# A graph network on one core: exp weights in PSUM, eight tile sums added in one operation

## The chip, the cores and the metric

The kernel runs on one core of a Trainium2 chip. The metric is the device time of one execution in microseconds (us). The engines of the core work side by side, each through its own queue of instructions: TensorE (PE; its weight loads are shown as PEld), VectorE (DVE), ScalarE (ACT), GpSimd (POOL) and SyncE (SP), which here only starts transfers. They wait for each other on semaphores. SBUF is the core's working memory; PSUM is the memory into which TensorE's matmuls write and add up.

## The reference

Four graph layers follow each other on 5,000 nodes of 128 features: a mean over neighbours, an edge network ("mlp"), an attention layer run twice with 16 heads ("gat"), and an attention layer with 2 heads ("dot"). There are 85,000 edges, sorted by their target. The attention layers are softmax passes; one of them, shortened:

```python
e = jax.nn.leaky_relu(al_s[src] + al_d[dst], NEG_SLOPE)
m = jax.ops.segment_max(e, dst, num_segments=N)
ex = jnp.exp(e - m[dst])
denom = jax.ops.segment_sum(ex, dst, num_segments=N)
alpha = ex / (denom[dst] + 1e-16)
msg = xh[src] * alpha[:, :, None]
out = jax.ops.segment_sum(msg, dst, num_segments=N)
```

In the dot layer the logit is the product of a query and a key, summed over 64 features for each of 2 heads.

## The kernel before, in words

**Tiles, steps, groups.** The targets are cut into 40 blocks of 128 nodes, the edges into 665 tiles of 128. A tile whose targets lie in two blocks is worked on once for each block; with this there are 704 steps (`STEPS`), in 88 groups (`NG`) of 8 (`G`). A group's source rows and one-hot matrices go through a ring of 4 buffers (`RING`). The program runs a sum pass, an mlp pass, two gat passes and a dot pass over all groups, with a phase over the nodes between them. The change is in the three passes that `softmax_pass` writes (L1210 on), and in the setup.

**A group in a softmax pass.** POOL gathers the 8 tiles' source rows from a table in memory with eight indirect transfers, `DMA_INDIRECT` (L1014, in `fetch_groups`); it begins a group when `values` of the group four before it is done. SP loads the one-hot matrices `Ob` and `Ot` (one the transpose of the other) and the segment starts `first`. Then, by semaphore name:

- `toedge` (PE, L1288): the targets' terms go to the edges, three matmuls a step. In the gat passes ACT has put the blocks' terms into `stageD` before (`stage`, L1234); in the dot pass PE takes them from `nodeQ` at blocks that it picks by eight registers.
- `prod` and `logit` (DVE), `logitT` (PE, a transpose), `segmax` (DVE, L1354, a scan along the edges), `segT` (PE, L1300, the transpose back), `lastmax` (DVE, L1362 to L1366, in three parts).
- `maxima` (PE, L1310) puts each tile's maxima at its nodes; PE tells this by `nmax`. `pen`, `tmax` and `max` (DVE, L1370 to L1405) carry them on along the steps: `newM2` is the last of them. `maxedge` (PE, L1318) takes the maxima back to the edges.
- `below` (DVE, L1410 and L1413): logit less maximum; `bound` tells it. `weight` (ACT, L1272): the exp of it, into columns of `V`. `values` (DVE, L1418): the gathered rows times the weight, into the other columns of `V`.
- `onehot32` (ACT, L1240) widens the one-hot. `sums` (PE, L1327): for each of the 8 steps one matmul, in two passes, of the one-hot with `V`, into a place of its own of `psA` (PSUM), 144 columns in gat and 130 in dot.
- `scale` (DVE, L1427) multiplies the accumulator `acc` of the group's first block by what the maximum has risen (`rescale`, ACT, L1266). The eight `added` (DVE, L1438) add one step's sums each to the block of `acc` that a register picks, one behind the other, each waiting for the one before.

**The order around the change.** Each engine's turns are written out by hand and run in software pipeline; `p` is a turn's group, and a turn works on groups before and after it too:

- ACT: `rescale(p)`, in gat `stage(p+2)`, `flags(p+1)` (L1244 to L1247: three small copies), `weight(p)`, in gat `note(p)` (L1261: eight small copies), `onehot32(p)`.
- PE: `maxima(p)`, in gat `toedge(p+1)`, `logitT(p+1)`, `maxedge(p)`, `segT(p+1)`, in dot `toedge(p+2)`, `sums(p-1)`.
- DVE: in gat `pen(p)`, `prod(p+1)`, `tmax(p)`, `logit(p+1)`, `max(p)`; in dot `prod(p+1)` and `logit(p+1)` first; then `scale(p-2)`, `segmax(p+1)`, the eight adds of p-2, `below(p)`, `lastmax(p+1)`, `values(p)`.

`loaded` reads a step's blocks or places from a table into registers of one engine (L184). In the sum and mlp passes, PE already adds up the sums at places picked by register (tables `blk` and `blk_rel`), after it has cleared them by matmuls with zeros (L1046), and DVE adds the eight places in one operation (L1055).

Of the kernel before, what the change touches and what calls it, by code (L numbers as in the profile page):

```python
# [12 lines left out]
P = 128  # L13
# [52 lines left out]
def program(nc, x, src, dst, w0, b0, w_edge, w_node, b_node, w1, as1, ad1, b1, w2, as2, ad2, b2,  # L66
# [14 lines left out]
    DH = D + HEADS1  # L81
    assert D == P and NB % G == 0 and REST and NG * G == STEPS and NG % RING == 0
# [11 lines left out]
    with ctx:  # L94
        def sb(name, shape, dt=F32):
            return ctx.enter_context(nc.sbuf_tensor(name, shape, dt))
# [19 lines left out]
        blk_rel = sb("blk_rel", [1, SP_], I32)  # L116
        ident = sb("ident", [P, P])
# [62 lines left out]
        def loaded(eng, which, table, g, n, most, of=None):  # L180
            if (eng.engine, which) not in reg_sets:
# [8 lines left out]
            maxedge, belowed, bound, weight, values, sums, scaled, added = credited = [  # L190
# [4 lines left out]
                    "weight", "values", "sums", "scaled", "added")]  # L195
        noted.per = added.per = G
# [123 lines left out]
        with nc.Block() as block:  # L320
            @block.vector
            def _(eng):
# [60 lines left out]
                do(eng.tensor_tensor, rel_g, blk_g, blk_g[:, :, 0:1].to_broadcast([1, SP_ // G, G]), ALU.subtract)  # L383
                do(eng.tensor_copy, row[0][:, 0:SP_], blk[:, :])
# [664 lines left out]
        def add_group(eng, p, w):  # L1049

            b = loaded(eng, "block", blk, p.g, 1, NB - 1, G)
            a = acc[:, bass.ds(b[0], G), 0:w]
            eng.wait_ge(*sums(p.g))
            eng.wait_ge(*added(p.g - 1))
            eng.tensor_tensor(a, a, psA[:, :, 0:w], ALU.add).then_inc(added.sem, G)  # L1055
# [154 lines left out]
        def softmax_pass(kind, table, h):  # L1210
# [8 lines left out]
            dst_logits = psD[:, :, :].rearrange("p g e -> p (g e)")[:, 0:HG].rearrange("p (g h) -> p g h", g=G)  # L1219

# [46 lines left out]

            def act_weight(eng, p):
                eng.wait_ge(*bound(p.g))
                eng.wait_ge(*sums(p.g - 2))  # L1270
                v = V[:, p.q, :, 0:VW].rearrange("p g (h c) -> p g h c", h=h)
                eng.activation(v[:, :, :, C:C + 1], by_head(below[:, p.q, 0:HG]).unsqueeze(3), ACT.Exp).then_inc(weight.sem, 1)  # L1272
# [48 lines left out]
            def pe_sums(eng, p):  # L1321
                eng.wait_ge(*values(p.g))
                eng.wait_ge(*onehot32(p.g))
                for j in range(G):
                    if j % 2 == 0:
                        eng.wait_ge(*added(p.g - 1, j + 1))
                    ins = eng.matmul(psA[:, j, 0:VW], O[:, p.q, j, :], V[:, p.q, j, 0:VW], start=True, stop=True)  # L1327
                ins.then_inc(sums.sem, 1)
# [86 lines left out]
            def dve_values(eng, p):  # L1415
                eng.wait_ge(*weight(p.g))
                v = V[:, p.q, :, 0:VW].rearrange("p g (h c) -> p g h c", h=h)
                eng.tensor_tensor(v[:, :, :, 0:C], heads(GT[:, p.k, :, f0:f0 + D], h),  # L1418
                                  v[:, :, :, C:C + 1].to_broadcast([P, G, h, C]), ALU.mult).then_inc(values.sem, 1)

            def dve_scale(eng, p):

                b = loaded(eng, "blocks", blk, p.g, G, NB - 1)
                a = at_block(acc, b[0], VW).rearrange("p (h c) -> p h c", h=h)
                eng.wait_ge(*rescale(p.g))
                eng.wait_ge(*added(p.g - 1))
                eng.tensor_tensor(a, a, wide(resc[:, p.q, 0:h], C + 1), ALU.mult).then_inc(scaled.sem, 1)  # L1427
                return b

            def dve_add(eng, p, b):  # L1430

                eng.wait_ge(*sums(p.g))
                eng.wait_ge(*scaled(p.g))
                for j in range(G):
                    a = at_block(acc, b[j], VW)
                    if j:
                        eng.wait_ge(*added(p.g, j - 1))
                    eng.tensor_tensor(a, a, psA[:, j, 0:VW], ALU.add).then_inc(added.sem, 1)  # L1438

            with nc.Block() as block:  # L1440
# [14 lines left out]
                @block.scalar  # L1455
                def _(eng):
                    def turn(p):
                        if p.has(RING):
                            copy_index(eng, p.plus(RING))
                        if p.has(0):  # L1460
                            act_rescale(eng, p)
                        if gat and p.has(2):
                            act_stage(eng, p.plus(2))
                        if p.has(1):
                            act_flags(eng, p.plus(1))
                        if p.has(0):
                            act_weight(eng, p)
                            if gat:
                                act_note(eng, p)
                            act_onehot32(eng, p)  # L1470
                    sweep(eng, NG, turn, early=RING)
# [21 lines left out]
                def _(eng):  # L1493
# [4 lines left out]
                    def turn(p):  # L1498
# [19 lines left out]
                        if p.has(-2):  # L1518
                            b = dve_scale(eng, p.plus(-2))
                        if p.has(1):  # L1520
                            dve_segmax(eng, p.plus(1))
                        if p.has(-2):
                            dve_add(eng, p.plus(-2), b)
# [9 lines left out]
                   maxedge, belowed, bound, weight, values, sums, scaled, added, *([staged, noted] if gat else [])), NG)  # L1533
# [45 lines left out]
```

## Time and profile before

| what | value |
|---|---|
| time, median of 3 runs | 7053.19 us (7041.78 to 7060.45) |
| the profiled execution's own time | 7045.52 us |
| its span | 7043.7 us |
| PE busy | 3393.4 us (48%) |
| DVE busy | 3048.6 us (43%) |
| ACT busy | 1651.8 us (23%) |
| POOL busy | 3345.8 us (48%) |
| mean granted TensorE clock | 0.598 of full speed |

The profile is of one execution. Its times are microseconds from the span's start, those of one instruction nanoseconds. Engines are busy only with instructions that do work; "issue" ahead of an instruction is idle time for which the profile shows no wait, "remote" a wait ended by something that the profile can't name by an instruction. Rows on an engine with a "q" behind its name are of its sequencer, which loads registers and issues. L12 is line 12 of the kernel. Matmuls are pipelined, and their ends are modelled. The idle time of an engine that is not on the path to the end costs nothing.

### The profile page before, as it was taken

What the parts mean: (1) busy time and instruction counts of PE and PEld (TensorE: products, weight loads), DVE (VectorE), ACT (ScalarE), POOL (GpSimd) and SP (SyncE); (2) the same over time, 40 slices, a digit from 0 to 9 for tenths busy, and PEclk for the clock granted to TensorE, in tenths of its full rate; (3) what the DMA queues carried; (4) which work ended last, traced back from release to release, by engine and by line L of the source; (5) the groups of instructions that cost most, each with busy time, mean ns of one, the idle gap of its engine ahead of it and who ended that gap; (6) DMA issues with size and microseconds to landing.
All of it is one profiled execution on the core that took longest, in us unless ns stands there. A gap on an engine that the chain in (4) does not pass through costs nothing. (4 is left out here: it accounts for less than half of the span.)

```text
span 7043.7 us, 118318 instructions
## 1 busy us (share of the span) xinstructions
PE 3393.4 (48%) x30932; PEld 2801.0 (40%) x30933; DVE 3048.6 (43%) x8646; ACT 1651.8 (23%) x5862; POOL 3345.8 (48%) x3550
## 2 busy tenths in 40 slices
PE   1444444455555553444444444544445445555554
PEld 1333333344444443443434333434444344444443
DVE  3221213311111144555555655555555845555556
ACT  1111112211111133333333333333333211111110
POOL 2666663355555505454545334544444044444442
PEclk9565556555655555555555555555555666666666
DMA  4233232222222203222322122222222133333332
GB/s 107 88 89 89 89 89 62 61 77 78 77 78 78 77 24 84 75 79 75 80 75 80 48 77 75 80 75 80 76 78 67 54 96 103 102 102 101 102 103 74
DMA packets 331557, 564.01 MB, mean 80 GB/s; under 512 B 79101, under 2 KB 149773, under 8 KB 331438
## 3 DMA queue, kind: packets, MB, share of 16 engines
q0 software_dynamic: 124288, 289.37, 15.8%
q1 hardware_dynamic: 207170, 273.48, 12.7%
q8 instruction: 43, 0.70, 0.0%
q14 instruction: 56, 0.46, 0.0%
HBM read 490.38 MB, written 72.84 MB: 80 GB/s over the span
## 5 line engine op out<-in xcount | busy, mean ns | idle before, releaser
L1014 POOL DMA_INDIRECT GT<-table,srcI x3520 | 3331.5, 946 | 3574.8 <-DVE V L1418 1411.0
L1327 PE MATMUL psA<-V,O 128*128 128x144 f32 (+1 forms) x4224 | 1019.7, 421 | 174.6 <-issue 109.7
L1327 PEld LDWEIGHTS psA<-V,O 128*128 128x128 f32 x4224 | 909.5, 305 | 279.7 <-issue 165.3
L1438 DVE TENSOR_TENSOR acc<-acc,psA 128x144 f32 (+1 forms) x2112 | 625.2, 296 | 504.1 <-issue 259.8
L1055 DVE TENSOR_TENSOR acc<-acc,psA 128x1032 f32 (+1 forms) x176 | 215.6, 1225 | 1117.6 <-remote 790.9
L1318 PE MATMUL psS<-newM,Ot 128*128 128x16 bf16 (+1 forms) x6336 | 212.2, 175 | 689.2 <-issue 394.8
L1310 PE MATMUL psS<-lastmax,Ob 128*128 128x17 bf16 (+1 forms) x6336 | 207.9, 172 | 657.5 <-DVE lastmax L1366 644.5
L1203 PE MATMUL psA<-V,O 128*128 128x128 f32 x1408 | 366.1, 402 | 317.4 <-issue 316.4
L1318 PEld LDWEIGHTS psS<-newM,Ot 128*128 128x128 bf16 x6336 | 189.0, 104 | 757.4 <-issue 443.3
L1310 PEld LDWEIGHTS psS<-lastmax,Ob 128*128 128x128 bf16 x6336 | 195.1, 102 | 706.9 <-issue 705.0
L1046 PE MATMUL psA<-zerob 1*128 1x258 bf16 (+1 forms) x704 | 152.3, 355 | 652.6 <-issue 371.0
L1203 PEld LDWEIGHTS psA<-V,O 128*128 128x128 f32 x1408 | 303.4, 295 | 380.7 <-issue 380.2
L1179 DVE TENSOR_TENSOR prod<-psD,GT 128x1024 f32<-128x1024 f32 x88 | 107.8, 1225 | 732.0 <-remote 634.0
L1272 ACT ACTIVATE V<-below 128x128 f32<-128x128 f32 (+1 forms) x264 | 96.2, 364 | 1385.7 <-DVE below L1413 1340.2
L1261 ACT COPY nodeM<-newM 128x16 f32 x1408 | 307.6, 218 | 350.4 <-ACT nodeM L1261 231.4
L1288 PE MATMUL psD<-nodeQ,Ot 128*128 x2112 | 286.5, 288 | 138.6 <-issue 132.3
L1046 PEld LDWEIGHTS psA<-zerob 1*128 1x128 bf16 x704 | 64.9, 112 | 703.8 <-issue 686.9
L1266 ACT ACTIVATE resc<-diff 128x16 f32<-128x16 f32 (+1 forms) x264 | 55.9, 212 | 1155.0 <-DVE acc L1427 544.7
L1418 DVE TENSOR_TENSOR V<-GT,V 128x1024 f32<-128x1024 f32 x264 | 321.9, 1219 | 2.2 <-ACT V L1272 2.2
L1410 DVE TENSOR_TENSOR below<-lg,psS 128x128 f32<-128x128 f32 (+1 forms) x264 | 65.3, 247 | 589.9 <-remote 588.2
L1134 PE MATMUL psA<-GT,O 128*128 128x129 f32 x1408 | 311.4, 410 | 0.0
L1134 PEld LDWEIGHTS psA<-GT,O 128*128 128x128 f32 x1408 | 288.0, 312 | 30.0 <-issue 30.0
(219 smaller groups left out, 5181.7 us busy)
## 6 DMA issues: line engine op xcount, KB each, us to landing
Ob<-onehots SPq DMA_DIRECT2D x352, 256.0 KB
Ot<-onehots_turned SPq DMA_DIRECT2D x352, 256.0 KB
GT<-table,srcI POOLq DMA_INDIRECT x3520
onehots<-Ob SPq DMA_DIRECT2D x88, 256.0 KB
onehots_turned<-Ot SPq DMA_DIRECT2D x88, 256.0 KB
first<-first_dram SPq DMA_DIRECT2D x176, 64.0 KB
first_dram<-GT SPq DMA_DIRECT2D x18, 384.0 KB, 5.1
table<-GT SPq DMA_DIRECT2D x40, 144.0 KB, 1.9
```

The lines of the kernel that those rows point to most:

```text
L1014: eng.indirect_dma_start(out=GT[:, p.k, j, 0:table.shape[1]], out_offset=None, in_=table, in_offset=bass.IndirectOffsetOnAxis(ap=srcI[:, p ...
L1046: eng.matmul(psA[:, a:a + 2, 0:w], zerob[0:1, 0:P], zerob[0:1, 0:2 * w], start=True, stop=False, skip_group_check=True)
L1055: eng.tensor_tensor(a, a, psA[:, :, 0:w], ALU.add).then_inc(added.sem, G)
L1134: ins = eng.matmul(to, O[:, p.q, j, :], GT[:, p.k, j, 0:w], start=False, stop=j == G - 1, skip_group_check=True)
L1203: ins = eng.matmul(to, O[:, p.q, j, :], V[:, p.q, j, 0:D], start=False, stop=j == G - 1, skip_group_check=True)
L1261: eng.copy(at_block(nodeM, b[j], h), by_step(newM[:, p.q, 0:HG])[:, :, j]).then_inc(noted.sem, 1)
L1288: ins = eng.matmul(to, Ot[:, p.k, j, :], of, start=part == 0, stop=part == 2)
L1310: ins = eng.matmul(maxima[:, j, :], Ob[:, p.k, j, :], part, start=n == 0, stop=n == 2)
L1318: ins = eng.matmul(edge_max[:, j, :], Ot[:, p.k, j, :], part, start=n == 0, stop=n == 2)
L1327: ins = eng.matmul(psA[:, j, 0:VW], O[:, p.q, j, :], V[:, p.q, j, 0:VW], start=True, stop=True)
L1418: eng.tensor_tensor(v[:, :, :, 0:C], heads(GT[:, p.k, :, f0:f0 + D], h), v[:, :, :, C:C + 1].to_broadcast([P, G, h, C]), ALU.mult).then_in ...
L1438: eng.tensor_tensor(a, a, psA[:, j, 0:VW], ALU.add).then_inc(added.sem, 1)
```

## The change

- The weights are computed twice by ACT: first into PSUM (`factors`, in the fourth bank of `psA`, told by `factor`), where `values` reads them, then, as before, into the columns of `V` for the sums (`weight`).
- `psA`'s first three banks hold nine places, three to a bank at a stride of 170 columns. `sums` adds each step's matmul up at the place of its block, picked by one of eight registers that PE loads from a new table `blk_off`. ACT clears the nine places for each group in one copy (`emptied`, `act_empty`), after the add of the group before; its turn has it between `flags(p+1)` and `weight(p)`, for group p-1.
- DVE loads one register for a group, scales, waits for the sums, and adds all nine places to nine blocks of `acc` in one operation; all of this now stands ahead of `segmax(p+1)`. `added` counts one for a group.
- The setup computes `blk_off` by six DVE operations on 768 elements.

```diff
+    PLACES, STRIDE, BANK = 9, 170, 512
...
+                do(eng.tensor_copy, row[0][:, 0:SP_], blk_rel[:, :])
+                do(eng.tensor_scalar, row[1][:, 0:SP_], row[0][:, 0:SP_], 3.0, float(BANK - 3 * STRIDE), ALU.is_ge, ALU.mult)
+                do(eng.scalar_tensor_tensor, out=row[1][:, 0:SP_], in0=row[0][:, 0:SP_], scalar=float(STRIDE),
+                   in1=row[1][:, 0:SP_], op0=ALU.mult, op1=ALU.add)
+                do(eng.tensor_scalar, row[0][:, 0:SP_], row[0][:, 0:SP_], 6.0, float(BANK - 3 * STRIDE), ALU.is_ge, ALU.mult)
+                do(eng.tensor_tensor, row[1][:, 0:SP_], row[1][:, 0:SP_], row[0][:, 0:SP_], ALU.add)
+                do(eng.tensor_copy, blk_off[:, :], row[1][:, 0:SP_])
...
+            factors = flatA[:, 3 * BANK:3 * BANK + HG].rearrange("p (g h) -> p g h", g=G)
+            places = flatA[:, 0:3 * BANK].rearrange("p (m e) -> p m e", e=BANK)[:, :, 0:3 * STRIDE]\
+                .rearrange("p m (n w) -> p m n w", w=STRIDE)[:, :, :, 0:VW]
...
+            def act_empty(eng, p):
+
+                eng.wait_ge(*added(p.g - 1))
+                apart(eng)
+                eng.copy(places, consts[:, 0:1, :].unsqueeze(1).to_broadcast([P, 3, 3, VW])).then_inc(emptied.sem, 1)
+
             def act_weight(eng, p):
+
                 eng.wait_ge(*bound(p.g))
+                eng.wait_ge(*values(p.g - 1))
+                eng.activation(factors, by_head(below[:, p.q, 0:HG]), ACT.Exp).then_inc(factor.sem, 1)
                 eng.wait_ge(*sums(p.g - 2))
...
             def pe_sums(eng, p):
+                off = loaded(eng, "places", blk_off, p.g, G, 2 * BANK + STRIDE)
                 eng.wait_ge(*values(p.g))
+                eng.wait_ge(*weight(p.g))
                 eng.wait_ge(*onehot32(p.g))
+                eng.wait_ge(*emptied(p.g))
+                apart(eng)
                 for j in range(G):
-                    if j % 2 == 0:
-                        eng.wait_ge(*added(p.g - 1, j + 1))
-                    ins = eng.matmul(psA[:, j, 0:VW], O[:, p.q, j, :], V[:, p.q, j, 0:VW], start=True, stop=True)
+                    ins = eng.matmul(flatA[:, bass.ds(off[j], VW)], O[:, p.q, j, :], V[:, p.q, j, 0:VW], start=False,
+                                     stop=j == G - 1, skip_group_check=True)
                 ins.then_inc(sums.sem, 1)
...
             def dve_values(eng, p):
-                eng.wait_ge(*weight(p.g))
+                eng.wait_ge(*factor(p.g))
+                eng.wait_ge(*sums(p.g - 2))
                 v = V[:, p.q, :, 0:VW].rearrange("p g (h c) -> p g h c", h=h)
-                eng.tensor_tensor(v[:, :, :, 0:C], heads(GT[:, p.k, :, f0:f0 + D], h),
-                                  v[:, :, :, C:C + 1].to_broadcast([P, G, h, C]), ALU.mult).then_inc(values.sem, 1)
-
-            def dve_scale(eng, p):
-
-                b = loaded(eng, "blocks", blk, p.g, G, NB - 1)
+                eng.tensor_tensor(v[:, :, :, 0:C], heads(GT[:, p.k, :, f0:f0 + D], h), wide(factors, C), ALU.mult)\
+                   .then_inc(values.sem, 1)
+
+            def dve_add(eng, p):
+
+                b = loaded(eng, "block", blk, p.g, 1, NB - 1, G)
                 a = at_block(acc, b[0], VW).rearrange("p (h c) -> p h c", h=h)
                 eng.wait_ge(*rescale(p.g))
                 eng.wait_ge(*added(p.g - 1))
                 eng.tensor_tensor(a, a, wide(resc[:, p.q, 0:h], C + 1), ALU.mult).then_inc(scaled.sem, 1)
-                return b
-
-            def dve_add(eng, p, b):
-
                 eng.wait_ge(*sums(p.g))
                 eng.wait_ge(*scaled(p.g))
-                for j in range(G):
-                    a = at_block(acc, b[j], VW)
-                    if j:
-                        eng.wait_ge(*added(p.g, j - 1))
-                    eng.tensor_tensor(a, a, psA[:, j, 0:VW], ALU.add).then_inc(added.sem, 1)
+                to = acc[:, bass.ds(b[0], PLACES), 0:VW].rearrange("p (m n) w -> p m n w", n=3)
+                eng.tensor_tensor(to, to, places, ALU.add).then_inc(added.sem, 1)
...
                             act_flags(eng, p.plus(1))
+                        if p.has(-1):
+                            act_empty(eng, p.plus(-1))
                         if p.has(0):
                             act_weight(eng, p)
...
                         if p.has(-2):
-                            b = dve_scale(eng, p.plus(-2))
+                            dve_add(eng, p.plus(-2))
                         if p.has(1):
                             dve_segmax(eng, p.plus(1))
-                        if p.has(-2):
-                            dve_add(eng, p.plus(-2), b)
                         if p.has(0):
                             dve_below(eng, p)
```

## Rows read from the trace of the kernel before

**Rows 1.** Windows, gat pass: busy us (instructions) by engine, PE clock, DMA share, GB/s.

```profile
2720.00:3950.00 1230.00, 599.95 (x7242) 497.18 (x7242) 657.19 (x2098) 411.82 (x1857) 612.86 (x648) 0.56 0.29 78
```

**Rows 2.** Source view, L1418: count, ns least/median/most, first and last start; gat, dot.

```profile
L1418 DVE TENSOR_TENSOR V<-GT,V x80: 1217/1218/1219, 2732.6 to 3936.4; 128x1024 f32<-128x1024 f32 x80
...
L1418 DVE TENSOR_TENSOR V<-GT,V x82: 1218/1221/1224, 5679.1 to 6938.7; 128x1024 f32<-128x1024 f32 x82
```

**Rows 3.** Timeline, one gat group: start, us, engine, line, tiles, count, [idle before].

```profile
3006.30 1.22 DVE L1418 TENSOR_TENSOR V<-GT,V 128x1024 f32<-128x1024 f32 x1
...
3006.63 0.79 PE L1310 MATMUL psS<-lastmax,Ob 128*128 128x17 bf16 x24 [3.68 <-DVE lastmax L1366]
...
3008.38 0.94 POOL L1014 DMA_INDIRECT GT<-table,srcI  x1 [5.50 <-DVE V L1418]
...
3010.95 0.81 PE L1318 MATMUL psS<-newM,Ot 128*128 128x16 bf16 x24 [1.61 <-issue]
...
3011.73 0.31 DVE L1427 TENSOR_TENSOR acc<-acc,resc 128x144 f32 x1 [0.84 <-issue]
...
3014.53 0.29 ACT L1247 CAST reset<-back 128x128 f32 x1
...
3016.98 0.30 DVE L1438 TENSOR_TENSOR acc<-acc,psA 128x144 f32 x1 [1.74 <-issue]
3017.13 0.95 POOL L1014 DMA_INDIRECT GT<-table,srcI  x1 [0.30 <-issue]
...
3020.10 0.29 DVE L1410 TENSOR_TENSOR below<-lg,psS 128x128 f32<-128x128 f32 x1 [2.81 <-remote]
...
3021.49 1.22 DVE L1418 TENSOR_TENSOR V<-GT,V 128x1024 f32<-128x1024 f32 x1
```

**Rows 4.** Waits, whole span: total us, times, longest.

```profile
DVE below L1410 <- remote: 588.2, 179, 9.3
```

**Rows 5.** Timeline, one dot group.

```profile
5917.48 3.37 PE L1327 MATMUL psA<-V,O 128*128 128x130 f32 x16
...
5919.42 0.95 POOL L1014 DMA_INDIRECT GT<-table,srcI  x1 [5.38 <-DVE V L1418]
...
5920.69 0.75 PE L1310 MATMUL psS<-lastmax,Ob 128*128 128x3 bf16 x24
...
5925.18 0.17 DVE L1370 TENSOR_SCALAR pen<-psS 128x8 f32<-128x8 f32 x1 [4.23 <-remote]
...
5927.82 0.30 DVE L1427 TENSOR_TENSOR acc<-acc,resc 128x130 f32 x1 [1.02 <-issue]
5928.03 0.40 DVE L1354 TENSOR_TENSOR_SCAN seg<-first,psT 16x128 f32<-16x128 f32 x1
...
5929.80 3.25 PE L1288 MATMUL psD<-nodeQ,Ot 128*128 x24 [0.96 <-issue]
5931.70 0.16 DVE L1410 TENSOR_TENSOR below<-lg,psS 128x16 f32<-128x16 f32 x1
...
5932.62 1.22 DVE L1418 TENSOR_TENSOR V<-GT,V 128x1024 f32<-128x1024 f32 x1
```

**Rows 6.** Prices, by line: busy us, mean ns; for L184 ns least/median/most.

```profile
L1055 DVE TENSOR_TENSOR acc<-acc,psA 128x1032 f32 (+1 forms) x176 | 215.6, 1225 | 1117.6 <-remote 790.9 <-PE psA L1134 154.8 <-PE psA L1203 109.5
...
L1240 ACT CAST O<-Ob 128x1024 f32<-128x1024 bf16 x264 | 274.1, 1038 | 0.0
...
L184 DVEq TENSOR_LOAD <-blk x440: 302/595/610, 126.8 to 7003.4; - x147
```

**Rows 7.** Timeline, tail of the first gat pass, no gathers running.

```profile
3988.94 3.40 DVE L1438 TENSOR_TENSOR acc<-acc,psA 128x144 f32 x8
...
3989.81 4.18 PE L1327 MATMUL psA<-V,O 128*128 128x144 f32 x16 [0.26 <-DVE acc L1438]
```

**Rows 8.** Timeline, mlp pass, PE.

```profile
1812.10 2.05 PE L1203 MATMUL psA<-V,O 128*128 128x128 f32 x16
...
1822.34 0.37 PE L1203 MATMUL psA<-V,O 128*128 128x128 f32 x1 [0.78 <-issue]
```

More of the change, by code:

```diff
@@ L116, in program @@
         blk_rel = sb("blk_rel", [1, SP_], I32)
+        blk_off = sb("blk_off", [1, SP_], I32)
         ident = sb("ident", [P, P])
@@ L189, in program @@
             lastmax1ed, lastmax2ed, nmax, pens, tmaxed, resets, carried, forward, newMed, newM1ed, newM2ed, drop, rescale, noted, \
-            maxedge, belowed, bound, weight, values, sums, scaled, added = credited = [
+            maxedge, belowed, bound, factor, weight, values, emptied, sums, scaled, added = credited = [
                 Count(sem(name)) for name in (
@@ L194, in program @@
                     "forward", "newMed", "newM1ed", "newM2ed", "drop", "rescale", "noted", "maxedge", "belowed", "bound",
-                    "weight", "values", "sums", "scaled", "added")]
-        noted.per = added.per = G
+                    "factor", "weight", "values", "emptied", "sums", "scaled", "added")]
+        noted.per = G
         ring_rows = [Count(sem(f"rows{r}"), 1, 16 * G) for r in range(RING)]
@@ L1054, in add_group @@
             eng.wait_ge(*added(p.g - 1))
-            eng.tensor_tensor(a, a, psA[:, :, 0:w], ALU.add).then_inc(added.sem, G)
+            eng.tensor_tensor(a, a, psA[:, :, 0:w], ALU.add).then_inc(added.sem, 1)
         def sum_pass(table):
@@ L1470, in turn @@
                             act_onehot32(eng, p)
-                    sweep(eng, NG, turn, early=RING)
+                    sweep(eng, NG, turn, early=RING, late=1)
                 @block.tensor
@@ L1532, in softmax_pass @@
                    lastmax1ed, lastmax2ed, nmax, pens, tmaxed, resets, carried, forward, newMed, newM1ed, newM2ed, drop, rescale,
-                   maxedge, belowed, bound, weight, values, sums, scaled, added, *([staged, noted] if gat else [])), NG)
+                   maxedge, belowed, bound, factor, weight, values, emptied, sums, scaled, added, *([staged, noted] if gat else [])), NG)
             rows_closed(NG)
```

## The prediction

> **What bounds the kernel now.** I read the stages first [rows 1]: in a softmax pass no engine is busy for more than 55% (DVE 657 of 1230 us, POOL 613), so a chain of waits sets the pace, not an engine. Then the starts of `values`, which opens a group's round [rows 2]: in the first gat pass 80 starts from 2732.6 to 3936.4, 15.24 us a group; in the dot pass 82 from 5679.1 to 6938.7, 15.55. With 88 groups in each of two gat passes and one dot pass that is some 4,050 us of the 7043.7 us span; the change touches little else.
>
> Then one gat group in order of time [rows 3]. From `values` at 3006.30 (call it V): `maxima` on PE at V+0.33; POOL's eight gathers from V+2.08 to V+11.78; `maxedge` on PE at V+4.65 to V+5.46; the scale at V+5.43; the last of the adds at V+10.68 to V+10.98; `below` at V+13.80; the next `values` at V+15.19. `below` needs `maxedge`, and that had ended 8.3 us earlier. It begins 2.02 us after the last gather's end (3017.13+0.95 to 3020.10), and what ended the wait is put down as "remote", 588.2 us in 179 such waits [rows 4]. I call this the **hold**: what PE finishes during a burst of gathers reaches the others only some 2 us behind the burst. The loop is then values to burst 2.08, burst 9.70, hold 2.02, `below` to values 1.39: 15.19. The adds end 2.8 us ahead of `below` and are not in it.
>
> The dot pass is different [rows 5]. `toedge` (24 matmuls, 3.25 us) comes late on PE, `sums` behind it, `maxima` behind those. In the round shown the burst starts at 5919.42, `maxima` ends at 5921.44, 2.02 us inside it, and `pen`, which needs it, starts at 5925.18, 3.74 us later: part of the hold. From `pen` the path goes on over the scale (5927.82), the adds and `below` (5931.70), which here begins as soon as DVE is free: the adds are on the path.
>
> **The change part by part.**
> - Setup: six more DVE operations of 768 elements on one partition. By the 1.225 us of a row with 1032 elements [rows 6] under 1 us each, and one partition gives no shorter a row: +4 us, 0 to 6.
> - `values` reads the weights from PSUM and waits for `factor` in place of `weight`: one exp for one exp. Its duration has no row; between the 1.22 us of now and 20% more, I take 1.22, since `L1055` with its PSUM operand is as fast. ACT's second exp runs beside `values`, and only `sums` waits for it: 0.
> - One add for eight. The eight take 3.40 us in the tail of the gat pass, where nothing disturbs them [rows 7]. The new one has 9 places of 144 columns (1296) or 130 (1170); by the row of 1032 elements and 1.225 us [rows 6] it takes between 1.23 us and, in proportion, 1.54; I take 1.50 and 1.38, near the upper end. That frees some 2 us of DVE a group: in gat beside the held `below`, so 0 there; in dot on the path.
> - The scale needs one register, not eight: DVE's row of loads has 0.30 us as its least and 0.59 as its median [rows 6]; the difference, 0.3 us, comes off ahead of the scale, on the path in dot.
> - `sums` accumulates at places picked by register. PE's queue gets a load of eight registers (0.59 by the same row, about 1 us with what follows it) and two waits, for `weight` (done before) and for ACT's clear. ACT's cast of 1024 elements takes 1.04 us [rows 6]: 1.0 to 1.3 for the clear. It starts at `added` of the group before, in mid-round; behind it on ACT stand `factor` and `weight`, behind `sums` on PE the next `maxima`.
> - The segment maximum moves behind the whole add on DVE, and with it `segT`, `lastmax` and in dot `toedge`, which PE issues after `segT`. No DMA is moved, and nothing goes past SP's or POOL's queue.
>
> **Where that leaves gat.** The new side loop: scale to V+5.74, add to about V+7.3; ACT's rescale, stage and flags to V+8.5 as now (its cast at 3014.53 ends them [rows 3]); clear to V+9.9; `sums`, 4.18 us undisturbed [rows 7], to V+14.2. The next `maxima` is due at V+15.5. It fits with 1.3 us to spare. The period stays 15.24, the gain is 0.
>
> **Where it leaves dot.** Now `toedge` starts 1.77 us behind segmax (5928.03) and ends at 5933.05, 5.2 us behind the scale's start. With the add (1.38) and a gap ahead of segmax that becomes 6.7. DVE reaches `values` sooner: scale 0.30, add 1.43, segmax 0.45, `below` and `lastmax` 0.92 (5931.70 to 5932.62), 3.1 us for 4.8. So `toedge` ends some 3.5 us behind `values`, where it ended 0.4 behind; `sums` (3.37 us in the round shown; 2.05 for as many passes at the mlp pass's best [rows 8]) and `maxima` (0.75) bring that to V+6.3 to 7.7, 4.2 us or more inside a burst that starts at V+2.08. Since 2.02 us inside cost a release 5.76 us behind the burst's start, I take the full hold for 4.2: 2.02 us behind its end. Then the round is serial: `pen` to scale 2.64−0.3, to values 3.1, to the burst 2.08, burst 9.70, hold 2.02: 19.2 us, and 0.1 more, as gat's mean stands above its round with what POOL pauses: **19.3**. Lower bound, if the release lags `maxima`'s end by the 3.74 us shown and no more: 15.6. Upper: 19.5.
>
> The sum: dot (19.3−15.55)×88 = +330, gat 0, setup +4. Against the profiled execution's 7045.5 us (span 7043.7) that is 7380; the median of the runs shown stands 7.7 above that execution, so **7385 us**, rounded down.
>
> **The rivals.**
> A. *Nothing slides: faster.* A `maxima` that ends ahead of the burst is told at once, and the state keeps itself: `pen` at V+4 puts the scale at V+6.4 and the end of `toedge` at V+13.1, ahead of the next values. Then the held `maxedge` ends the round as in gat, at 14.8 to 14.9 a group: −0.7×88 = −62, so 6995. It decides at about 1 us of `maxima` inside the burst; below that each round begins earlier than the last, above it later. Against: rounds now stand at 2.02, and `toedge` comes later. Chance 0.27.
> B. *Dot slides, gat does not*, the forecast: 0.36, at 7090 to 7400.
> C. *Both slide.* It takes 1.3 us on ACT or PE between gat's add and the next `maxima`. Against me speaks the mlp pass, which already sums at places picked by register: late in a burst its passes come singly, one of 0.37 us behind 0.78 us of idling, where at best 16 take 2.05 [rows 8]. Once `maxima` ends inside the burst it is told at V+13.8; to the scale 4.0 (its end at V+1.13 to V+5.43, less 0.3 for the load), add 1.9, segmax to values 1.6: 21.3 us a round from then on. +6.05×176 = +1065 on top of B: 8450; with half of the groups 7920. Chance 0.30.
> D. *Gat alone slides*: 7053+1065−60 = 8058. Chance 0.05.
> E. *Every operation saved comes off.* 2 us over 264 groups, −528: 6525. The Trainium skill, VectorE: DVE Perf Modes, section "The TRN2 errata", has each vector operation pay a fixed latency, so that many small ones are better merged to 512 elements or more; this case's row of 1032 elements at 1.225 us fits the formula given there, (N+151)/0.96 ns, which for 1296 gives an estimate of 1.51 us. That what DVE saves is what the kernel saves, gat's 2.8 us between the last add and `below` speak against [rows 3]. Chance 0.02.
>
> **How the numbers follow.** About 0.3%, 21 us, is what a measurement of this kernel can tell from no change. A is faster (0.24) or at its weak end the same (0.03); E faster; of B 0.03 is the same, where the release lags little; C and D are slower. Faster 0.26, same 0.06, slower 0.68. The range reaches from A's 6985 over B to the greater part of C, 8460; E and what lies beyond those ends of A and C stay out. The slower cases alone: 7090 to 8460.
>
> **What would show it.** In the profile after: one add of 9 x 144 at 1.5 us and one of 9 x 130 at 1.4; ACT's clear at 1.0 to 1.3; `values` at 1.22; gat's starts 15.2 apart with `below` waiting for "remote" as now; dot's starts 19.3 apart, `maxima` 4 us inside the burst, and the wait of `pen` grown from 4.2 to some 8 us. Dot's starts at 14.9 would be A: the step wrong is that `toedge` ends 3.5 us behind `values`. Gat's starts near 21, with DVE waiting ahead of `prod` or `pen` for the burst's end, would be C: the 1.3 us to spare wrong.

## The result, and the profile after

| | before | after |
|---|---|---|
| median of 8 runs each, us | 7048.19 | 7350.99 |
| lowest to highest, us | 7041.37 to 7060.45 | 7344.75 to 7355.09 |
| ratio to before | 1 | 1.0428, 95% interval 1.0416 to 1.0439 |
| span of the profiled execution, us | 7043.7 | 7345.9 |
| DVE busy, us | 3048.6 | 2831.8 |
| ACT busy, us | 1651.8 | 2001.5 |

The change makes the kernel 4.3% slower; 7385 us were forecast. DVE works 217 us less, and the kernel takes 303 us more.

The starts of `values`, after, in the gat and the dot pass (source view, columns as in [rows 2]):

```profile
L1443 DVE TENSOR_TENSOR V<-GT,psA x81: 1212/1214/1217, 2733.2 to 3948.4; 128x1024 f32<-128x1024 f32 x81
...
L1443 DVE TENSOR_TENSOR V<-GT,psA x82: 1214/1222/1224, 5693.9 to 7242.5; 128x1024 f32<-128x1024 f32 x82
```

Gat takes (3948.4−2733.2)/80 = 15.19 us a group, as before (15.24); dot takes (7242.5−5693.9)/81 = 19.12, where it took 15.55. Times 88 that is +314 us, all of the loss. `values` itself is as fast with its weights in PSUM.

The new operations on the profile's page of after (busy us, mean ns, idle before and what ended it):

```profile
L1456 DVE TENSOR_TENSOR acc<-acc,psA 128x1296 f32 (+1 forms) x264 | 385.7, 1461 | 50.5 <-PE psA L1350 23.6
...
L1284 ACT COPY psA<-consts 128x1296 f32<-128x1296 f32 (+1 forms) x264 | 317.9, 1204 | 222.8 <-issue 127.5
```

One dot round of after, in order of time (timeline: start, us, engine, line); it answers to [rows 5]:

```profile
6324.53 1.22 DVE L1443 TENSOR_TENSOR V<-GT,psA 128x1024 f32<-128x1024 f32 x1
...
6324.81 3.23 PE L1309 MATMUL psD<-nodeQ,Ot 128*128 x24 [0.98 <-issue]
...
6326.60 0.94 POOL L1023 DMA_INDIRECT GT<-table,srcI  x1 [7.57 <-DVE V L1443]
...
6329.21 3.83 PE L1350 MATMUL psA<-V,O 128*128 128x130 f32 x16 [1.17 <-issue]
...
6332.83 0.82 PE L1331 MATMUL psS<-lastmax,Ob 128*128 128x3 bf16 x24
...
6335.35 0.95 POOL L1023 DMA_INDIRECT GT<-table,srcI  x1 [0.30 <-issue]
...
6338.18 0.17 DVE L1394 TENSOR_SCALAR pen<-psS 128x8 f32<-128x8 f32 x1 [7.53 <-remote]
...
6340.47 0.29 DVE L1452 TENSOR_TENSOR acc<-acc,resc 128x130 f32 x1 [0.58 <-issue]
...
6340.87 1.37 DVE L1456 TENSOR_TENSOR acc<-acc,psA 128x1170 f32 x1
...
6343.64 1.22 DVE L1443 TENSOR_TENSOR V<-GT,psA 128x1024 f32<-128x1024 f32 x1
```

`toedge` (L1309) ends 3.51 us behind `values`; `sums` (L1350) starts 1.17 us later and takes 3.83; `maxima` (L1331) ends 7.05 us inside the burst; `pen` starts 1.88 us behind the end of the last gather (6335.35+0.95). The round is `pen` to scale 2.29, scale to `values` 3.17, to the burst 2.07, burst 9.70, hold 1.88: 19.11.

One gat round of after, which answers to [rows 3]:

```profile
3005.55 1.21 DVE L1443 TENSOR_TENSOR V<-GT,psA 128x1024 f32<-128x1024 f32 x1
...
3013.37 0.30 ACT L1259 CAST reset<-back 128x128 f32 x1
...
3015.53 1.24 ACT L1284 COPY psA<-consts 128x1296 f32<-128x1296 f32 x1 [1.86 <-issue]
...
3017.00 4.20 PE L1350 MATMUL psA<-V,O 128*128 128x144 f32 x16 [3.71 <-issue]
...
3019.26 0.29 DVE L1434 TENSOR_TENSOR below<-lg,psS 128x128 f32<-128x128 f32 x1 [6.51 <-remote]
...
3020.65 1.21 DVE L1443 TENSOR_TENSOR V<-GT,psA 128x1024 f32<-128x1024 f32 x1
...
3020.99 0.84 PE L1331 MATMUL psS<-lastmax,Ob 128*128 128x17 bf16 x24
```

The time that DVE saves here is spent in front of `below`, which now waits 6.51 us where it waited 2.81 [rows 3]. Here `sums` ends at 3021.20, 0.55 us behind the next `values`. This round is one of the latest: of 156 rounds of the two gat passes `sums` ends behind the next `values` in 12, and in the median 0.46 us ahead of it. A more usual round, with the clear, `sums` and the next `values`:

```profile
5058.51 1.24 ACT L1284 COPY psA<-consts 128x1296 f32<-128x1296 f32 x1 [1.11 <-issue]
...
5059.99 4.17 PE L1350 MATMUL psA<-V,O 128*128 128x144 f32 x16 [2.87 <-ACT psA L1284]
...
5064.39 1.21 DVE L1443 TENSOR_TENSOR V<-GT,psA 128x1024 f32<-128x1024 f32 x1
```

So gat has kept its round, with half a microsecond or less to spare in most rounds.

### The profile page after: what moved, and what is told of

Read it like the earlier page. It is cut to its first block and busy times, and to the rows that moved or that the text cites. A ratio compares the mean times of both kernels' runs of the same rounds, so it can differ in the third digit from the quotient of the medians.

```text
span 7345.9 us, 116530 instructions
## 1 busy us (share of the span) xinstructions
PE 3377.5 (46%) x30932; PEld 2833.8 (39%) x30933; DVE 2831.8 (39%) x6804; ACT 2001.5 (27%) x6390; POOL 3336.9 (45%) x3550
## 5 line engine op out<-in xcount | busy, mean ns | idle before, releaser
L1350 PE MATMUL psA<-V,O 128*128 128x144 f32 (+1 forms) x4224 | 1040.6, 437 | 551.2 <-issue 396.1
L1350 PEld LDWEIGHTS psA<-V,O 128*128 128x128 f32 x4224 | 964.7, 325 | 617.6 <-issue 617.6
L1212 PEld LDWEIGHTS psA<-V,O 128*128 128x128 f32 x1408 | 299.6, 294 | 372.5 <-issue 372.3
L1456 DVE TENSOR_TENSOR acc<-acc,psA 128x1296 f32 (+1 forms) x264 | 385.7, 1461 | 50.5 <-PE psA L1350 23.6
L1284 ACT COPY psA<-consts 128x1296 f32<-128x1296 f32 (+1 forms) x264 | 317.9, 1204 | 222.8 <-issue 127.5
L1309 PE MATMUL psD<-nodeQ,Ot 128*128 x2112 | 285.8, 285 | 99.9 <-issue 93.8
L1321 PE MATMUL psT<-ident,seg 128*128 128x128 f32 (+1 forms) x264 | 106.0, 402 | 479.6 <-issue 295.8
L1443 DVE TENSOR_TENSOR V<-GT,psA 128x1024 f32<-128x1024 f32 x264 | 321.2, 1216 | 5.6 <-ACT psA L1290 5.5
L1394 DVE TENSOR_SCALAR pen<-psS 128x8 f32<-128x8 f32 x264 | 43.7, 166 | 710.7 <-remote 687.9
L1173 ACT ACTIVATE V<-prod 128x1024 f32<-128x1024 f32 x88 | 93.0, 1057 | 804.6 <-DVE prod L1188 740.1
```

What stands on the lines that cost most here:

```text
L1212: ins = eng.matmul(to, O[:, p.q, j, :], V[:, p.q, j, 0:D], start=False, stop=j == G - 1, skip_group_check=True)
L1284: eng.copy(places, consts[:, 0:1, :].unsqueeze(1).to_broadcast([P, 3, 3, VW])).then_inc(emptied.sem, 1)
L1309: ins = eng.matmul(to, Ot[:, p.k, j, :], of, start=part == 0, stop=part == 2)
L1350: ins = eng.matmul(flatA[:, bass.ds(off[j], VW)], O[:, p.q, j, :], V[:, p.q, j, 0:VW], start=False, stop=j == G - 1, skip_group_check=True)
L1456: eng.tensor_tensor(to, to, places, ALU.add).then_inc(added.sem, 1)
```

## The experiments

The runs were spread over several chips; on two of them the kernel before takes 6951 and 6954 us, on the others 7048 to 7059. So a time is compared by its ratio to the kernel before on the same chip, and otherwise by the length of a round. In the diffs "-" is the kernel that is named, the changed one where none is. T is the theory of the prediction: in dot, what PE does behind `values` (toedge, sums, maxima) ends deep in the burst and is told only at its end.

**1. The add behind the segment maximum.** One part of the change undone: the order on DVE.

```diff
-                            dve_add(eng, p.plus(-2))
+                            b = dve_add(eng, p.plus(-2))
                         if p.has(1):
                             dve_segmax(eng, p.plus(1))
+                        if p.has(-2):
+                            dve_places(eng, p.plus(-2), b)
```

(`dve_add` now ends with the scale; `dve_places` is the rest of it.)

> The changed kernel with the one add put back behind the segment maximum on DVE (scale, segmax, add). Theory T (the order on DVE makes toedge, and with it sums and maxima, late on PE, so that maxima ends deep in the burst of gathers and is told only behind it): toedge ends 2.1 us behind values instead of 3.5, maxima 4.4 to 5.8 us inside the burst; the dot pass falls from 19.1 to between 15.5 and 17.5 us a group, the time to 7035 to 7220, about 7130. Rival R1 (the register load and ACT's clear ahead of sums are to blame, the order is not): dot stays at 19 us, the time at about 7350. If the order alone were the cause: dot near 14.9, 7000 us. Gat stays at 15.1 in each.

Measured: ratio 1.0379 (1.0361 to 1.0396). Dot, in the source view:

```profile
L1443 DVE TENSOR_TENSOR V<-GT,psA x77: 1216/1223/1224, 5705.2 to 7099.2; 128x1024 f32<-128x1024 f32 x77
```

That is 18.34 us a group: outside T's 15.5 to 17.5, and nearest to R1's 19. Still R1 doesn't follow: the lines of one round show that `toedge` did come forward.

```profile
6308.46 3.23 PE L1309 MATMUL psD<-nodeQ,Ot 128*128 x24 [0.98 <-issue]
...
6311.83 0.95 POOL L1023 DMA_INDIRECT GT<-table,srcI  x1 [9.19 <-DVE V L1443]
...
6312.85 3.83 PE L1350 MATMUL psA<-V,O 128*128 128x130 f32 x16 [1.16 <-issue]
...
6316.48 0.82 PE L1331 MATMUL psS<-lastmax,Ob 128*128 128x3 bf16 x24
...
6323.17 0.17 DVE L1394 TENSOR_SCALAR pen<-psS 128x8 f32<-128x8 f32 x1 [8.87 <-remote]
```

`toedge` ends ahead of the burst, yet `maxima` still ends 5.47 us inside it, and the release comes 11.34 us behind the burst's start. So in this kernel the order alone is not the whole cause. What can do the rest is the load ahead of `sums`, or `values` that comes sooner by what DVE saves; experiments 2, 6 and 7 take these apart.

**2. The order alone, in the kernel before.**

```diff
                             b = dve_scale(eng, p.plus(-2))
-                        if p.has(1):
-                            dve_segmax(eng, p.plus(1))
                         if p.has(-2):
                             dve_add(eng, p.plus(-2), b)
+                        if p.has(1):
+                            dve_segmax(eng, p.plus(1))
```

> The kernel before with one edit: its eight adds put ahead of the segment maximum on DVE; no places, no clear, no weights in PSUM. Theory T: maxima slides 5 us or more into the burst in the dot pass, 19.9 to 21.4 us a group (pen to scale 2.6, adds to values 5.1, to the burst 2.1, release 10.1 to 11.6 us behind its start), so 7430 to 7560 us. Rival R1 (places, load and clear are to blame): about 7050, dot near 15.5.

Measured: ratio 1.0725 (1.0707 to 1.0743), and in dot 21.06 us a group:

```profile
L1418 DVE TENSOR_TENSOR V<-GT,V x78: 1218/1220/1223, 5711.1 to 7332.5; 128x1024 f32<-128x1024 f32 x78
```

T holds: without places, clear and weights in PSUM, moving the segment maximum behind the adds costs dot some 5.5 us a group. In the round from 6300.88 `toedge` ends 3.57 us behind `values`, as in the changed kernel, `maxima` ends 5.30 us inside the burst, and `pen` starts 11.42 us behind the burst's start.

**3. The weights back in `V`.** The second part undone: `values` reads them from SBUF, and ACT's other exp is gone.

```diff
-                eng.wait_ge(*factor(p.g))
-                eng.wait_ge(*sums(p.g - 2))
+                eng.wait_ge(*weight(p.g))
...
-                eng.tensor_tensor(v[:, :, :, 0:C], heads(GT[:, p.k, :, f0:f0 + D], h), wide(factors, C), ALU.mult)\
+                eng.tensor_tensor(v[:, :, :, 0:C], heads(GT[:, p.k, :, f0:f0 + D], h),
+                                  v[:, :, :, C:C + 1].to_broadcast([P, G, h, C]), ALU.mult)\
```

> The changed kernel without its weights in PSUM: one exp by ACT into V, values reads it there, as before. Theory T: 7350, within 20 us, gat 15.1 and dot 19.1 us a group, values 1.22 us. Rival R3 (the second exp or the PSUM operand costs the time): 7050 to 7200.

Measured: ratio 1.0472 (1.0451 to 1.0493); dot (7134.5−5711.2)/75 = 18.98 us a group, and `values` 1.22 us:

```profile
L1440 DVE TENSOR_TENSOR V<-GT,V x76: 1220/1227/1229, 5711.2 to 7134.5; 128x1024 f32<-128x1024 f32 x76
```

The loss is all there without the weights in PSUM; R3 is out. The changed kernel was not run on this chip, so whether that part gains or loses a few tenths of a per cent stays open.

**4. Half of the gathers.**

```diff
-                for j in range(G):
+                for j in range(G if isinstance(p.g, int) and p.g < RING else most):
                     eng.indirect_dma_start(
```

(`most` is 4 in the softmax passes, and the rings' counts follow.)

> The changed kernel with 4 gathers a group in place of 8 in the softmax passes, from their fifth group on (the rows of the other 4 tiles are left as they lie, so half of the sources are not those of the group). The burst is then 4.7 us. Theory T, with a hold that ends some 2 us behind the burst: in dot maxima now ends at 9.3 us behind values, after the hold's end at 8.7, and is told at once, 14.7 us a group; gat, whose below comes with the hold's end, falls to 10.5 to 11.5. In all about 6275 us. Rival R2 (what PE finishes is told 4.4 us late in any case, burst or not): dot stays at 19 us, in all about 6650.

Measured: 6994.69 us, one run, beside 6951.2 of the kernel before. In dot a round takes (6878.2−5755.9)/78 = 14.39 us by its source view, for 14.7 expected. The last gather, `maxima` and `pen` of one round:

```profile
6323.30 0.95 POOL L1023 DMA_INDIRECT GT<-table,srcI  x1 [0.30 <-issue]
...
6325.77 0.82 PE L1333 MATMUL psS<-lastmax,Ob 128*128 128x3 bf16 x24
...
6326.62 0.17 DVE L1396 TENSOR_SCALAR pen<-psS 128x8 f32<-128x8 f32 x1 [3.02 <-PE psS L1333]
```

`maxima` ends 2.34 us behind the end of the last gather and is told at once (6326.59 to 6326.62, the row names PE itself): R2's fixed lag is out, and with it goes the slow dot round, though `toedge`, load, clear and `sums` are those of the changed kernel. Gat is the miss of this expectation: 15.64 us, not 10.5 to 11.5.

```profile
2997.64 1.22 DVE L1445 TENSOR_TENSOR V<-GT,psA 128x1024 f32<-128x1024 f32 x1 [0.60 <-ACT psA L1292]
...
2999.79 0.95 POOL L1023 DMA_INDIRECT GT<-table,srcI  x1 [8.30 <-DVE V L1445]
...
3001.62 0.79 PE L1333 MATMUL psS<-lastmax,Ob 128*128 128x17 bf16 x24
...
3005.49 0.17 DVE L1396 TENSOR_SCALAR pen<-psS 128x8 f32<-128x8 f32 x1 [6.64 <-remote]
```

With rounds that short the loop over the clear and `sums` is too long: `sums` starts with `values` (2997.63), `maxima` ends 2.62 us inside the burst, and gat is held as rival C described. So the whole time, 6275 us by the expectation, is missed too.

**5. The clear twice.** One suspected cost doubled.

```diff
+                eng.copy(places, consts[:, 0:1, :].unsqueeze(1).to_broadcast([P, 3, 3, VW])).then_inc(emptied0.sem, 1)
+                eng.wait_ge(*emptied0(p.g))
                 eng.copy(places, consts[:, 0:1, :].unsqueeze(1).to_broadcast([P, 3, 3, VW])).then_inc(emptied.sem, 1)
```

> The changed kernel with ACT's clear of the nine places done twice, one behind the other, so that sums starts 1.2 to 1.3 us later in every round. In gat sums now ends only 0.5 us behind the next values. Theory T (gat stands just ahead of the same slide): maxima and toedge are pushed into the burst and told behind it, gat goes to about 21 us a group, some 1,040 us more than the changed kernel. Rival R4 (gat has room, since the burst's end sets its round): gat stays at 15.1, the time within 20 us of the changed kernel. Dot in both: 19 us, the clear ends ahead of sums there.

Measured: ratio 1.206 (1.201 to 1.2109), 8527.84 us where the changed kernel takes 7358.34 on the same chip (in its own run, as foretold: ratio 1.0426, 1.0409 to 1.0444, and dot (7236.7−5703.3)/80 = 19.17 us a group):

> The changed kernel itself, so that it stands beside the others on one chip: ratio to the kernel before 1.043, gat 15.1 and dot 19.0 us a group.

With the clear twice gat goes to (4484.1−2755.3)/79 = 21.88 us a group:

```profile
L1445 DVE TENSOR_TENSOR V<-GT,psA x80: 1214/1222/1223, 2755.3 to 4484.1; 128x1024 f32<-128x1024 f32 x80
```

and one round reads

```profile
3317.85 1.24 ACT L1286 COPY psA<-consts 128x1296 f32<-128x1296 f32 x1
...
3319.33 4.21 PE L1352 MATMUL psA<-V,O 128*128 128x144 f32 x16 [3.05 <-ACT psA L1286]
3319.34 1.22 DVE L1445 TENSOR_TENSOR V<-GT,psA 128x1024 f32<-128x1024 f32 x1 [1.95 <-ACT psA L1292]
...
3321.42 0.95 POOL L1023 DMA_INDIRECT GT<-table,srcI  x1 [13.02 <-DVE V L1445]
...
3323.33 0.83 PE L1333 MATMUL psS<-lastmax,Ob 128*128 128x17 bf16 x24
...
3333.08 0.29 DVE L1361 TENSOR_TENSOR lg<-psD,GT 128x128 f32<-128x128 f32 x1 [1.49 <-remote]
```

Here `sums` starts with `values`, `maxima` ends 2.74 us inside the burst, and gat's `prod` (L1361), which needs `toedge`, starts 11.66 us behind the burst's start. T holds: 1.24 us more on ACT cost gat 6.7 us a group. Rival C was real and missed by less than 1.24 us. Dot, expected unmoved, went to 20.04 us (80 starts from 6807.2 to 8390.0). There the expectation looked at `sums` alone: on ACT `factor` stands behind the second clear, and `values` now waits for it in each of these 80 rounds, 86.0 us in all or 1.08 us a round, where in the changed kernel it doesn't wait.

**6. The load early.** The kernel of experiment 1, with PE's load of the places at the start of its turn.

```diff
                     def turn(p):
+                        if p.has(-1):
+                            off = loaded(eng, "places", blk_off, p.plus(-1).g, G, 2 * BANK + STRIDE)
                         if p.has(0):
                             pe_maxima(eng, p)
```

> The changed kernel with the add behind the segment maximum, as in the first experiment, and PE's load of the eight places moved to the start of PE's turn, so that sums follows toedge with no 1.2 us between. Theory T: maxima ends 4.7 us inside the burst instead of 5.5 to 5.9 and is told about 10.1 us behind its start, or stays out in more groups: dot 16 to 17.7 us a group against 18.0 of the first experiment, 25 to 170 us less than it. Rival R1 in its pure form (load and clear are all): dot back at 15.5.

Measured: ratio 1.0305 (1.0286 to 1.0324), against 1.0379 without it (on another chip). Dot's 81 starts from 5703.5 to 7162.8 make 18.24 us a group, near the first experiment's 18.34 and above the 16 to 17.7 expected. The two ratios stand 0.7% apart, some 0.6 us a group; more than that the load is not worth, and it is not what holds dot in its long round.

**7. The same, and 1.9 us of idle work.** Between the add and `below` DVE is made as late as the eight adds made it.

```diff
                             dve_places(eng, p.plus(-2), b)
+                            if not gat:
+                                dve_pad(eng, p.plus(-2))
```

(`dve_pad` takes the maximum of the scratch tile `prod` with itself, over 1024 and then 512 elements.)

> The kernel of the third order experiment (add behind segmax, load of the places early) with 1.9 us of idle work on DVE put between the add and below in the dot pass (two operations on a scratch tile, 1.22 and 0.69 us; results untouched). DVE then takes as long from scale to values as the eight adds took. Theory T (what counts is where the train of PE stands against values, whose end starts the burst): values and the burst come 1.9 us later, toedge ends about 0.5 us behind values as before the change, maxima stays 1 to 3 us inside the burst, and the dot pass gets faster by the added work: 15.3 to 16 us a group against 17.9 without it, ratio to the kernel before 0.998 to 1.006 against 1.03. Rival R6 (DVE's path sets dot's round): 1.9 us a group slower, near 19.8, ratio 1.055.

Measured: ratio 1.0026 (1.0014 to 1.0038).

```profile
L1443 DVE TENSOR_TENSOR V<-GT,psA x79: 1214/1216/1218, 5657.5 to 6866.2; 128x1024 f32<-128x1024 f32 x79
```

Dot takes (6866.2−5657.5)/78 = 15.50 us, 2.7 us less than without the added work (which ran on another chip; the two ratios, 1.0305 and 1.0026, tell the same). The rounds are uneven, from 12.0 to 23.9 us. R6 is out, and this is the clearest sign for T: the burst follows `values`, and a `values` that comes sooner than PE's train is worse than a later one.

**8. Another order on PE.** In dot, `toedge` directly behind `maxima`, and `sums` ahead of `segT`:

```diff
-                        if gat and p.has(1):
-                            pe_toedge(eng, p.plus(1))
+                        d = 1 if gat else 2
+                        if p.has(d):
+                            pe_toedge(eng, p.plus(d))
...
+                        if not gat and p.has(-1):
+                            pe_sums(eng, p.plus(-1))
                         if p.has(1):
                             pe_segT(eng, p.plus(1))
-                        if not gat and p.has(2):
-                            pe_toedge(eng, p.plus(2))
-                        if p.has(-1):
+                        if gat and p.has(-1):
                             pe_sums(eng, p.plus(-1))
```

> The changed kernel with another order on PE in the dot pass: toedge directly behind maxima, and sums ahead of segT, so that nothing stands between segT and the next maxima. Theory T (what costs is the train toedge, sums, maxima on PE behind values): maxima ends about 1 us behind values, ahead of the burst, and the round ends with the held maxedge, 14.7 to 15.3 us a group: 6990 to 7050 us where the kernel before takes 7048, ratio 0.99 to 1.0. Rival R1 (the load and the clear ahead of sums are to blame, both of which stay): dot at 18 us or more.

Measured: ratio 1.018 (1.0163 to 1.0197), dot (7087.2−5712.7)/81 = 16.97 us. `maxima` is where T put it, but the round is 2 us longer than T's 14.7 to 15.3:

```profile
6305.16 0.78 PE L1331 MATMUL psS<-lastmax,Ob 128*128 128x3 bf16 x24 [1.03 <-DVE lastmax L1390]
...
6306.88 0.95 POOL L1023 DMA_INDIRECT GT<-table,srcI  x1 [5.74 <-DVE V L1443]
...
6314.78 0.38 PE L1350 MATMUL psA<-V,O 128*128 128x130 f32 x1 [0.47 <-issue]
...
6315.50 0.57 PE L1350 MATMUL psA<-V,O 128*128 128x130 f32 x1 [0.34 <-issue]
...
6318.40 0.41 DVE L1378 TENSOR_TENSOR_SCAN seg<-first,psT 16x128 f32<-16x128 f32 x1 [5.96 <-remote]
```

`maxima` ends 0.94 us ahead of the burst, and 2.2 us a group are back (19.17 to 16.97 on this chip), with load and clear as they were: R1 is out. But now more of PE's work lies in the burst: `sums` goes singly late in it, as in the mlp pass [rows 8], and `segmax` waits until 6318.40 for `logitT`.

**9. The segment maximum ahead of the scale**, with the early load, in gat and dot:

```diff
+                        if p.has(1):
+                            dve_segmax(eng, p.plus(1))
                         if p.has(-2):
                             dve_add(eng, p.plus(-2))
-                        if p.has(1):
-                            dve_segmax(eng, p.plus(1))
```

> The changed kernel with the segment maximum ahead of the scale on DVE and the load of the places early on PE. Theory T: toedge starts 0.5 to 0.7 us sooner than with segmax behind the scale, maxima ends some 4 us inside the burst and is told 8.6 to 10.1 us behind its start, or stays out: 16 to 17.6 us a group in dot, ratio to the kernel before 1.005 to 1.025.

Measured: 7479.01 us, 7258.79 to 7566.33, beside 6953.68 of the kernel before; no ratio is given, as its executions stand so far apart. All of them are above T's upper end, 1.025 times the kernel before: gat, of which the expectation says nothing, slid. The profiled execution shows two lengths of the round in one pass. The first gat pass, before and after one moment in it:

```profile
L1442 DVE TENSOR_TENSOR V<-GT,psA x33: 1212/1214/1215, 2695.7 to 3174.3; 128x1024 f32<-128x1024 f32 x33
...
L1442 DVE TENSOR_TENSOR V<-GT,psA x45: 1214/1222/1223, 3265.5 to 4197.4; 128x1024 f32<-128x1024 f32 x45
```

33 starts are 14.96 us apart, then 45 are 21.18 us apart: gat slides in mid-pass and stays there. In the second gat pass it slides too (36 starts from 4934.0 to 5679.3, 21.29 us apart) and comes back (12 from 5695.7 to 5860.8, 15.01 us apart). Dot, meanwhile, takes (7355.4−6145.9)/80 = 15.12 us, less than the 16 to 17.6 expected.

**10. The same in dot alone.**

```diff
+                        if not gat and p.has(1):
+                            dve_segmax(eng, p.plus(1))
                         if p.has(-2):
                             dve_add(eng, p.plus(-2))
-                        if p.has(1):
+                        if gat and p.has(1):
                             dve_segmax(eng, p.plus(1))
```

> The kernel of the experiment with the segment maximum ahead of the scale, but with that order in the dot pass alone; gat has the changed kernel's order, so that nothing there comes between the maximum's chain and the add. Theory T: gat does not slide, its round is that of the kernel before; dot stands at 14.8 to 15.0 us a group as in that experiment, against 15.2 to 15.5 of the kernel before: ratio to it 0.995 to 0.999, about 0.997. If gat's slide there came from the early load on PE and not from the segment maximum's place: gat slides again, ratio 1.04 to 1.09.

Measured: ratio 1.0103 (1.0086 to 1.012). Gat does not slide: it was the segment maximum's place ahead of the scale in gat, and not the early load. (Its place ahead of the add alone does not do it: experiment 6 has that and the early load, and its gat takes (3895.1−2768.5)/74 = 15.22 us.) Dot is a miss for T, which expected 14.8 to 15.0 us and a ratio below 1: it takes (7013.5−5705.3)/79 = 16.56 us on this chip, with rounds of 14.8, 16.3 and 18.5 us beside each other. The short round of the last experiment, on another chip, is not kept here, and why stays open.

**11. The kernel before, with the segment maximum ahead of the scale.**

```diff
+                        if p.has(1):
+                            dve_segmax(eng, p.plus(1))
                         if p.has(-2):
                             b = dve_scale(eng, p.plus(-2))
-                        if p.has(1):
-                            dve_segmax(eng, p.plus(1))
```

> The kernel before with one edit: the segment maximum ahead of the scale on DVE, beside the load of its eight registers. Theory T: toedge starts about 1 us sooner and ends ahead of values, so that sums follows values at once; maxima ends 1.1 to 2.1 us inside the burst in every round and is told at the slots 4.3 or 5.7 us behind its start: dot 14.8 to 15.3 us a group against 15.5, 15 to 55 us less, ratio 0.992 to 0.998. Rival (the scale is only pushed back by the scan): 15.6 to 15.8, ratio 1.001 to 1.003. Gat as before in both.

Measured: ratio 0.9989 (0.998 to 0.9998), dot 80 starts from 5655.4 to 6839.9, 14.99 us a group. Dot is in T's range, and the ratio has T's direction, but less than it named (0.992 to 0.998); dot's round in the kernel before was not profiled on this chip, so where the rest went stays open. It is the only kernel here that is not slower than the one before, and it gains 0.1%.

## Why the prediction was right

- **The sum.** Dot +3.75 us a group was forecast, +3.57 measured; gat 0, measured −0.05; 7385 us, measured 7351. It went as case B.
- **Dot, step by step.** "`toedge` ends some 3.5 us behind `values`": 3.51. "`sums` and `maxima` bring that to V+6.3 to 7.7": V+9.12, since `sums` starts 1.17 us behind `toedge` (the load that the part on `sums` priced at about 1 us was left out of this line) and takes 3.83 us. It made no difference, as the full hold was taken: "2.02 us behind the burst's end" was 1.88. That 4.2 us inside are enough for the full hold was a choice which the rows did not settle, with 15.6 us as its other end; the runs bear it out within a microsecond. By the prediction's numbers a full hold releases 9.70+2.02 = 11.72 us behind the burst's start; in experiment 6, where `maxima` ends 4.0 us inside in the median round, it is 10.8, and in experiment 2, at 4.0 to 5.9 us inside, 11.4 in 70 of 76 rounds. `pen` to scale 2.34 forecast, 2.29 measured; scale to `values` 3.1, measured 3.17.
- **The prices.** The add 1.50 and 1.38 us forecast, 1.50 and 1.37 measured; the clear 1.0 to 1.3, measured 1.24 and 1.14; `values` 1.22, measured 1.21 to 1.22.
- **The rule of rival E.** The Trainium skill, VectorE: DVE Perf Modes, section "The TRN2 errata", gave 1.51 us as an estimate for the merged add, and the trace agrees: 1.50. Merging did take DVE's time down, by 217 us; none of it came off the kernel.
- **Gat, the step that was mis-sized.** "It fits with 1.3 us to spare" counts on a clear that follows ACT's flags at once. In the 156 rounds it does so in 48; in 87 it starts some 1.2 us later and in 11 some 1.9, idle time that the rows put down as "issue". In the median round `sums` ends at V+14.7 instead of V+14.2, some 0.8 us ahead of the next `maxima`. In the round shown from 3005.55 the flags ended at V+8.12 (3013.67), the clear began at V+9.98, and `sums` ended at V+15.65, 0.55 us behind the next `values`. The period held all the same, and experiment 5 shows that 1.24 us more tip it over by the 6 us that rival C named (21.3 forecast for that state, 21.9 measured).
- **What the runs corrected.** The prediction laid dot's slide on the segment maximum behind the add and on the earlier `values` together. Experiment 2 shows that the order is enough by itself, experiment 1 that putting it back is not enough once the add is short, and experiment 7 that the earlier `values` is what keeps its round long then. T gives the direction better than the size: its range for dot was met in experiments 2, 7 and 11 and missed in 1, 6, 8, 9 and 10. How late a release comes when `maxima` ends 1 to 4 us inside a burst, it doesn't tell.

## What to carry to other kernels

Where results of one engine reach the others only after a burst on another, a group's round can have two lengths that each last for many rounds (gat's 15.0 and 21.2 us in experiment 9), and an operation made shorter can tip it into the longer one: it brings the burst forward, and the rest doesn't follow. So ask of every saving what it starts sooner, and what is still on its way at that moment; idle time in front of a wait is the margin, and it is worth measuring by making the suspect longer. A round that keeps its length may have lost most of its slack, as gat's did.

## What the hardware showed beside that

Most of the releases inside a burst come at set times behind its start. In the kernel before, dot's `pen` follows the first gather of its burst after 2.85, 4.30, 5.76 [rows 5], 7.11 and 8.61 us, some 1.43 us apart, in 67 of 76 rounds; two of these rounds, each with the first gather's row and that of `pen`:

```profile
5744.27 0.95 POOL L1014 DMA_INDIRECT GT<-table,srcI  x1 [7.24 <-DVE V L1418]
...
5751.38 0.17 DVE L1370 TENSOR_SCALAR pen<-psS 128x8 f32<-128x8 f32 x1 [5.59 <-remote]
...
6400.71 0.95 POOL L1014 DMA_INDIRECT GT<-table,srcI  x1 [4.36 <-DVE V L1418]
...
6403.56 0.17 DVE L1370 TENSOR_SCALAR pen<-psS 128x8 f32<-128x8 f32 x1 [1.24 <-remote]
```

The gathers are 1.25 us apart, so it isn't their beat. The trace also has the moments at which semaphores count up. In the bursts of the changed kernel's three softmax passes they follow the end of PE's instruction by 4.5 us in the median, that of DVE's and ACT's by 0.01 us; so what is late is on PE's side, and DVE is not slow to hear it. (For the `maxima` that ends at 6333.65 above, the moment is 6338.16, and `pen` starts at 6338.18.) As the ends of matmuls are modelled, the trace can't tell late work of PE from late telling.

ACT is slowed in gat's bursts in another way. In front of the clear it works on register instructions, which the profile does not count as busy. Those of L1259, in the second gat pass, where they run in the burst, and in dot, where they run behind it (ns least/median/most):

```profile
L1259 ACTq ALU_OP  x79: 15/700/729, 4206.5 to 5390.4; - x79
...
L1259 ACTq ALU_OP  x80: 35/35/35, 5729.4 to 7239.9; - x80
```

Such instructions fill most of the late clear's "issue". What holds PE's results and ACT's register instructions back in a burst, no run here shows; for PE's, experiment 4 shows that it is the burst.
